# Sparse graph attention on one core: row diagonals by ScalarE, the even and odd sums added on TensorE, a shorter row chain, 16 narrow blocks by ScalarE

**Profile.** How to read it: one execution, slowest core, us unless ns; L and a number is a source line. 1 busy time by engine, 2 the same in 40 slices (tenths; PEclk the granted TensorE clock), 3 DMA queues, 4 the chain that set the end, 5 groups by cost and what they waited for, 6 DMA issues and landing times.

```text
span 1331.3 us, 22342 instructions
## 1 busy us (share of the span) xinstructions
PE 1132.7 (85%) x8986; PEld 459.3 (35%) x9026; DVE 1247.9 (94%) x1318; ACT 1065.6 (80%) x1084; POOL 197.5 (15%) x180
## 2 busy tenths in 40 slices
PE   2526777999899998999898989999899989998997
PEld 1412222333333333334333333333333334433333
DVE  5899999999999999999999999999999988998975
ACT  5867777888798898888888888889778776777865
POOL 0001111111111212012111112122101201120202
PEclk9858898999999999999999999999999999999999
DMA  9598776676666675666666676666555544442000
GB/s 259 219 351 288 287 282 232 235 254 228 227 226 228 241 270 199 227 239 227 236 239 230 226 267 222 216 239 239 208 190 182 171 170 138 177 166 106 11 1 9
DMA packets 55063, 278.28 MB, mean 209 GB/s; under 512 B 21168, under 2 KB 21168, under 8 KB 22192
## 3 DMA queue, kind: packets, MB, share of 16 engines
q1 hardware_dynamic: 53616, 272.66, 58.5%
q0 software_dynamic: 1344, 4.20, 1.0%
HBM read 274.74 MB, written 2.10 MB: 208 GB/s over the span
## 4 chain that ended last, share of the span: by engine, by line
DVE 39%; PE 33%; issue 19%; ACT 8%; DMA 1%; DVEq 0%; POOL 0%; SPq 0%; ACTq 0%; POOLq 0%
DVE dump L630 20%; DVE weights L675 16%; PE acc L863 15%; PE dens L880 9%; PE masked_ps L844 8%; ACT weights L445 4%; ACT codes L431 2%; PE aux L811 1%; ACT codes L399 1%; DMA adj_buf<-in_adj 1%; DVE chunk_max L630 0%; ACT s_rows L405 0%; PE aux L894 0%; DVE full_sums L687 0%; DVE var L568 0%
## 5 line engine op out<-in xcount | busy, mean ns | idle before, releaser
L445 ACT ACTIVATE weights<-weights,s_cols 128x1024 f32<-128x1024 f32 (+3 forms) x600 | 564.1, 963 | 188.2 <-DVE weights L675 183.5
L675 DVE SCALAR_TENSOR_TENSOR weights<-u_rows,v_cols,masked_ps 128x1024 f32<-128x1024 f32 (+3 forms) x600 | 604.8, 1047 | 49.7 <-PE masked_ps L844 43.5
L630 DVE CUSTOM_DVE_ANT_0 dump<-s_rows,codes 128x2048 uint8<-128x2048 bf16 x256 | 596.2, 2329 | 6.2 <-ACT codes L431 5.0
L863 PE MATMUL acc<-weights,ent 128*64 128x512 f32 (+1 forms) x2176 | 520.9, 592 | 53.7 <-ACT weights L445 43.5
L431 ACT ACTIVATE codes<-adj_buf 128x2048 fp8e4<-128x2048 int32 x200 | 378.9, 1897 | 10.6 <-DMA adj_buf<-in_adj 7.4
L844 PE MATMUL masked_ps<-shifts,codes 128*128 128x128 bf16 x4096 | 304.0, 223 | 82.8 <-DVE weights L675 58.7
L844 PEld LDWEIGHTS masked_ps<-shifts,codes 128*128 128x128 fp8e4 x4096 | 237.4, 99 | 356.3 <-DVE weights L675 226.6
L880 PE MATMUL dens<-weights,ones 128*32 128x512 f32 (+1 forms) x2176 | 291.6, 597 | 0.0
L863 PEld LDWEIGHTS acc<-weights,ent 128*64 128x64 f32 x2176 | 130.3, 138 | 241.4 <-issue 141.9
L312 POOL TENSOR_SCALAR codes<-adj_buf 128x2048 uint8<-128x2048 int32 x56 | 106.1, 1894 | 542.1 <-DVE chunk_max L630 370.4
L880 PEld LDWEIGHTS dens<-weights,ones 128*32 128x32 f32 x2176 | 43.4, 109 | 177.4 <-issue 173.2
(11 more groups left out here) (101 smaller groups left out, 294.2 us busy)
## 6 DMA issues: line engine op xcount, KB each, us to landing
adj_buf<-in_adj SPq DMA_DIRECT2D x256, 1024.0 KB, 4.8
ent<-in_L_gnn_entity_embs SPq DMA_DIRECT2D x4, 512.0 KB, 6.7
codes<-in_x SPq DMA_DIRECT2D x4, 512.0 KB, 9.5
x_tile<-in_x POOLq DMA_DIRECT2D x6, 256.0 KB, 6.2
out<-h_tile POOLq DMA_DIRECT2D x6, 256.0 KB, 5.0
x_tile<-in_x POOLq DMA_DIRECT2D x2, 128.0 KB, 4.4
out<-h_tile POOLq DMA_DIRECT2D x2, 128.0 KB, 3.9
x_tile<-in_x POOLq DMA_DIRECT2D x1, 192.0 KB, 6.0
```

What stands on the lines that cost most here:

```text
L445: nc.scalar.activation(weights[:, n, cols], weights[:, n, cols], ACT.Exp, bias=s2_cols[:, j:j + 1]).then_inc(weights_ready, 1)
L630: dve.tensor_tensor_reduce(out=dump[:, :], in0=s2_rows[:, c * CH:(c + 1) * CH], in1=codes[:, code_slot(g, c), k, :].bitcast(U8), scale=1.0 ...
L675: dve.scalar_tensor_tensor(out=weights[:, n, cols], in0=u_rows[:, g % 2, 0:w], scalar=v_cols[:, j:j + 1], in1=mask_slot(s), op0=ALU.max, o ...
L863: pe.matmul(acc[odd * F:(odd + 1) * F, w], ent[:, j + odd, 0:F], weights[:, n, cols.start + w.start:cols.start + w.stop], start=(j == 0), ...
```

**Starting point.**

- time, median of 3 runs: 1335.38 us (1334.55 to 1335.62)
- time of the profiled execution: 1333.43 us
- span of the profiled execution: 1331.3 us
- busy: VectorE (DVE): 1247.9 us (94%)
- busy: TensorE matmul (PE): 1132.7 us (85%)
- busy: ScalarE (ACT): 1065.6 us (80%)
- busy: GpSimd (POOL): 197.5 us (15%)
- HBM traffic: 278.28 MB moved by DMA, mean 209 GB/s

**Reference program.**

```python
h = jnp.maximum(_layernorm(x, axis=-1), 0.0)           # x: 8192 x 64, float32
Wh, We = h @ W, entity_embs @ W                        # entity_embs: 8192 x 64
scores = (Wh @ a1)[:, None] + (We @ a2)[None, :]       # 8192 x 8192
e = jnp.where(scores > 0, scores, 0.2 * scores)
e = jnp.where(adj > 0, e, -9e15)                       # adj: 8192 x 8192, int32
attention = softmax(e, axis=1)
return x + elu(attention @ entity_embs + h)
```

**Modification.** ScalarE makes the diagonals, one 128 x 128 copy with a per-row scale for each tile, in place of one VectorE product for each group. The even and the odd half of the feature sums are added by TensorE while it turns them, by a product with a 128 x 64 matrix that is two identities on top of each other; VectorE then only divides. The mean of the entities that a row without neighbours gets is added by GpSimd instead. The row chain of VectorE has one operation less. In the first group (4 tiles, blocks of 128 x 512) 16 of 64 steps go to ScalarE. The steps lag four behind the chunks instead of two, and the pieces of the finish are moved.

```diff
-    LAG = 2
+    LAG = 4
...
-    ON_ACT = tuple(2 * n + 1 for n in range(32) if n % 4 == 2)
+
+    ON_ACT = {8: tuple(range(5, 64, 8)), 4: tuple(range(3, 64, 4))}
...
         def on_act(s):
             g = s // NJ
-            return s % NJ in ON_ACT and SIZES[g] == GT and SIZES[g + 1] == GT
+            return g + 1 < NG and SIZES[g + 1] == GT and s % NJ in ON_ACT[SIZES[g]]
+
+        def swapped(s):
+
+            return on_act(s) and HALVES[s // NJ] == 2
...
-            return s + 2 if on_act(s) else s if s > 0 and on_act(s - 1) else s + 1
+            return s + 2 if swapped(s) else s if s > 0 and swapped(s - 1) else s + 1
...
+            pool.wait_ge(edges_ready, 2 + GT // 2)
+            pool.tensor_scalar(edge_least[:, :], edge_byte[:, :], 1.0, -0.5, ALU.mult, ALU.add).then_inc(edges_ready, 1)
+            pool.wait_ge(ident_step, 2)
+            pool.tensor_tensor(fold[:, :], ident[:, 0:F], ident[:, F:2 * F], ALU.add).then_inc(fold_ready, 1)
...
+                    pool.wait_ge(bare_known, g + 1)
                     if g > 0:
-                        pool.wait_ge(turn_taken, first_round[g])
+                        pool.wait_ge(h_step, 4 * g)
                     pool.tensor_tensor(bare_sums[:, 0:n, :],
-                                       ent_sum[:, :].rearrange("p (o f) -> p o f", o=1).to_broadcast([P, n, FA]),
+                                       ent_mean[:, 0:F].rearrange("p (o f) -> p o f", o=1).to_broadcast([P, n, F]),
                                        row_bare[:, g % 2, 0:n].rearrange("p (t o) -> p t o", o=1
-                                                                         ).to_broadcast([P, n, FA]),
+                                                                         ).to_broadcast([P, n, F]),
...
-                    pool.wait_ge(h_step, 3 * g + 3)
+                    pool.wait_ge(h_step, 4 * g + 3)
+                    pool.wait_ge(bare_ready, g + 1)
+                    pool.tensor_tensor(h, h, bare_sums[:, 0:n, :], ALU.add).then_inc(h_step, 1)
+                elif part == 5:
+                    pool.wait_ge(h_step, 4 * g + 4)
                     pool.wait_ge(y_ready, g + 1)
-                    pool.tensor_tensor(h, h, full_sums[:, 0:n, 0:F], ALU.add).then_inc(res_ready, 1)
-                elif part == 5:
+                    pool.tensor_tensor(h, h, y_tile[:, 0:n, :], ALU.add).then_inc(res_ready, 1)
...
-            PLACES = {4: 0, 8: 1, 12: 2, 16: 3, 32: 4, 40: 5, 44: 6, 48: 7, 52: 8, 58: 9}
+            PLACES = {4: 0, 8: 1, 12: 2, 16: 3, 20: 4, 28: 5, 36: 6, 40: 7, 44: 8, 48: 9, 52: 10}
...
-                nc.scalar.activation(ent_sum[:, :], ent_sum_ps, ACT.Copy).then_inc(ent_sum_copied, 1)
+                nc.scalar.activation(ent_mean[:, :], ent_sum_ps, ACT.Copy, scale=1.0 / M).then_inc(ent_sum_copied, 1)
...
+            def make_diagonals(g):
+                act.wait_ge(row_step, ROW_STEPS * (g + 1))
+                if g > 1:
+                    act.wait_ge(masked, NJ * (g - 1))
+                for k in range(SIZES[g]):
+                    last = nc.scalar.activation(shifts[:, g % 2, k, :], ident[:, :], ACT.Copy,
+                                                scale=row_shift[:, k:k + 1])
+                last.then_inc(shifts_ready, 1)
...
                         make_weights(s)
-                    if on_act(s + 2):
+                    if swapped(s + 2):
                         make_relu(s + 2)
+                    if on_act(s + 3) and not swapped(s + 3):
+                        make_relu(s + 3)
                     later(s)
+                if q + 1 in first_chunk:
+                    make_diagonals(chunks[q][0])
...
+                dve.wait_ge(edges_ready, 2 + GT // 2)
+                dve.tensor_scalar(edge_scaled[:, :], edge_byte[:, :], s2_scale[:, 0:1], None,
+                                  ALU.mult).then_inc(consts_ready, 1)
...
+                    dve.wait_ge(bare_ready, g - 1)
                 dve.tensor_reduce(code_max[:, 0:n], chunk_max[:, g % 2, 0:n, :], AX.X, ALU.max).then_inc(row_step, 1)
                 dve.wait_ge(row_step, done + 1)
                 if g == 0:
-                    dve.wait_ge(edges_ready, 2 + GT // 2)
-                kinds = slice(0, n) if g > 0 else slice(GT, GT + n)
-                dve.tensor_tensor(row_gap[:, 0:n], code_max[:, 0:n], edge_byte[:, kinds],
-                                  ALU.subtract).then_inc(row_step, 1)
+                    dve.wait_ge(consts_ready, 4)
+                dve.scalar_tensor_tensor(out=row_max[:, 0:n], in0=code_max[:, 0:n], scalar=s2_scale[:, 0:1],
+                                         in1=edge_scaled[:, kinds], op0=ALU.mult, op1=ALU.subtract
+                                         ).then_inc(row_step, 1)
+                dve.tensor_tensor(row_bare[:, g % 2, 0:n], code_max[:, 0:n], edge_least[:, kinds],
+                                  ALU.is_le).then_inc(bare_known, 1)
                 dve.wait_ge(row_step, done + 2)
-                dve.tensor_scalar(row_max[:, 0:n], row_gap[:, 0:n], s2_scale[:, 0:1], None,
-                                  ALU.mult).then_inc(row_step, 1)
-                dve.tensor_scalar(row_bare[:, g % 2, 0:n], row_gap[:, 0:n], -0.5, HUGE,
-                                  ALU.is_le, ALU.mult).then_inc(row_step, 1)
-                dve.wait_ge(row_step, done + 4)
                 dve.tensor_tensor(row_lin[:, 0:n], row_max[:, 0:n], s1x08[:, tiles], ALU.add).then_inc(row_step, 1)
-                dve.wait_ge(row_step, done + 5)
+                dve.wait_ge(row_step, done + 3)
                 dve.scalar_tensor_tensor(out=row_top[:, 0:n], in0=row_max[:, 0:n], scalar=SLOPE, in1=row_lin[:, 0:n],
                                          op0=ALU.mult, op1=ALU.max).then_inc(row_step, 1)
-                dve.wait_ge(row_step, done + 6)
+                dve.wait_ge(row_step, done + 4)
+                if g > 0:
+                    dve.wait_ge(shifts_ready, g)
                 dve.scalar_tensor_tensor(out=row_shift[:, 0:n], in0=row_top[:, 0:n], scalar=big[:, 0:1],
                                          in1=edge_sign[:, kinds], op0=ALU.subtract,
                                          op1=ALU.mult).then_inc(row_step, 1)
-                dve.wait_ge(row_step, done + 7)
-                dve.tensor_tensor(shifts[:, g % 2, 0:n, :],
-                                  ident[:, :].rearrange("p (o f) -> p o f", o=1).to_broadcast([P, n, P]),
-                                  row_shift[:, 0:n].rearrange("p (t o) -> p t o", o=1).to_broadcast([P, n, P]),
-                                  ALU.mult).then_inc(shifts_ready, 1)
...
-            def add_bare(g, r):
-
-                tiles = slice(half_tiles(g, r).start, half_tiles(g, r).stop)
-                turned = aux[:, 0:(tiles.stop - tiles.start) * P].rearrange("p (t f) -> p t f", f=P)
-                dve.wait_ge(sums_turned, first_round[g] + r + 1)
-                dve.wait_ge(bare_ready, g + 1)
...
+            def take_dens(g):
+                n, m, halves = SIZES[g], min(SIZES[g], FT), HALVES[g]
+                dve.wait_ge(sums_turned, 2 * g + 1)
+                parts = aux[:, 0:m * P].rearrange("p (t h k f) -> p h t k f", h=halves, k=4 // halves, f=32)[:, :, :, :, 0]
+                dve.tensor_reduce(den[:, 0:halves * m].rearrange("p (h t) -> p h t", h=halves), parts, AX.X,
+                                  ALU.add).then_inc(den_step, 1)
+                dve.wait_ge(den_step, 3 * g + 1)
+                dve.wait_ge(bare_known, g + 1)
+                dve.tensor_tensor(den[:, 0:n], den[:, 0:n], row_bare[:, g % 2, 0:n], ALU.add).then_inc(den_step, 1)
+                dve.wait_ge(den_step, 3 * g + 2)
+                dve.reciprocal(inv_den[:, 0:n], den[:, 0:n]).then_inc(den_step, 1)
+
...
+                dve.wait_ge(sums_turned, 2 * g + 2)
                 if g > 0:
                     dve.wait_ge(res_ready, g)
-                dve.tensor_tensor(full_sums[:, tiles, 0:F], turned[:, :, 0:F], bare_sums[:, tiles, 0:F],
-                                  ALU.add).then_inc(full_step, 1)
-                dve.wait_ge(full_step, first_full[g] + r + 1)
-                dve.tensor_tensor(full_sums[:, tiles, 0:F], turned[:, :, F:2 * F], full_sums[:, tiles, 0:F],
-                                  ALU.add).then_inc(turn_taken, 1)
-
...
-                dve.tensor_tensor(full_sums[:, 0:n, 0:F], full_sums[:, 0:n, 0:F],
+                dve.tensor_tensor(y_tile[:, 0:n, :], aux[:, 0:n * F].rearrange("p (t f) -> p t f", f=F),
                                   inv_den[:, 0:n].rearrange("p (t o) -> p t o", o=1).to_broadcast([P, n, F]),
                                   ALU.mult).then_inc(y_ready, 1)
...
             def later(s):
                 g, j = s // NJ - 1, s % NJ
-                if g < 0:
-                    return
-                for r in range(HALVES[g]):
-                    if j == 13 + 4 * r:
-                        add_bare(g, r)
-                if j == 13 + 4 * HALVES[g]:
```

(125 more changed lines are left out.)

8 lines of the change are left out of this document (3 added, 5 removed).

**After the run.** The kernel needs nearly the same time, 0.25% more.

The changed kernel takes 1338.42 us (median of 9, 1336.31 to 1341.28) against 1334.98 us: a ratio of 1.0025 (1.0015 to 1.0036), 3.4 us slower. The profiled execution took 1339.66 us, its span is 1337.9 us.

The account below looks back on a forecast made before the run. The prediction took VectorE to set the pace once the first row tiles are coded. Gains of 15 us (wide stages), 10 (first stage) and 3 (later stages) made 28 us gross; with 8 us lost to waits it gave 1315 us, between 1302 and 1331.

Parts of the forecast that it names:

- the lag of four steps: Steps four behind the chunks: hides the row chain, but packs each group's last four steps behind one chunk; no separate size.
- 8 us of extra waits: VectorE's waits for masks, 32 us in all before: 8 us of the gain was expected to become more such wait.
- the strongest counter-case: Nine group boundaries: four packed steps wait 3.6 us each for TensorE, 32 us, ending at 1340 us; slower by over 0.2%, 0.11.
- Work taken off VectorE should come back nearly one for one: Wide groups and narrow first stage: VectorE sets the pace, so its saved work shortens the time, 3.0 us per wide group.
- five such stages: Wide stages: diagonal product, four additions and one row-chain step leave VectorE, 3.0 us each, 15 us in all.
- The narrow blocks: First stage: 16 blocks of 0.74 us leave VectorE, 11 us, plus 1.5 us of diagonals and additions; counted as 10 us.
- The last four stages: Stages after the wide ones, not filled by VectorE (79.1 of 90 us, TensorE 83.9): 3 us from all of them.
- ScalarE's diagonals: Eight per wide group on ScalarE, each under 0.72 us, claimed to fit into its 21 idle us.

**Why the prediction was wrong.**

Forecast was 1315 us (1302 to 1331) with a chance of 0.82 of faster; measured is 1338.4 us, 3.4 us slower than before. A stage here runs from one group's row chain to the next one's, and a wide stage is one in which steps and chunks are both of eight-tile groups.

**The main cause is the lag of four steps.** With the lag put back to two and all else changed, the kernel takes 1324.0 us, 10.9 us below the kernel before; the lag of four adds 14.4 us to that and turns a gain into a loss. In the kernel before, the lag alone costs 24.7 us (1359.6). The forecast had it as a line that hides the row chain, and gave 8 us of extra waits to it and all else. That term was mis-sized, and its way of acting was wrong: I blamed the four steps packed behind one chunk, but with these spread over two chunks the kernel still takes 1336.1 us. So the strongest counter-case that I named, 1340 us by that bunch, was near the time for the wrong reason. 12.4 of the 14.3 us of span that the lag adds to the changed kernel lie in the last four stages, whose chunks are of six, four and two tiles or none. In the one before the last chunk, 4.3 us longer, ScalarE waits for slots of the code ring (8.3 us against 2.2 with the lag of two; in the kernel before 11.3 with the lag of four and 3.1 with its own), and exponentials that TensorE needs stand behind it. In the first of the four, 5.5 us longer, VectorE waits 5.1 us more for masks (16.0 against 10.9), and TensorE's clock was granted at half in two stretches in which eight feature sums took 3.3 instead of 1.94 us; TensorE is busy 4.0 us more there (132.0 against 128.0) than with the lag of two, where the clock stayed at 1.00. That the lag costs the time is shown; that it does so through the slots and the clock is read from the traces and was not tested. I had priced the lag by VectorE's and TensorE's pace and not asked what else waits for a step: the code slots.

**"Work taken off VectorE should come back nearly one for one" failed.** I read it from 143.7 busy us in 146. The work did go: 3.4 us of busy time less in a wide stage, where 3.0 was forecast. But five such stages were to give 15 us, and the four of them that can be measured alone gave none, with the lag of two either (587.1 us before, 590.0 after, 587.0 with the lag of two). Nor did it cost much to put work back: with the diagonals made by VectorE again it was busy 10.3 us more, and the kernel took 2.1 us longer. When VectorE was relieved further, by 10.4 us in a wide stage with the lag of two, the stage fell by 3.2 us and VectorE's idle time rose from 3.5 to 10.6 us, waiting for masks. Relieving TensorE by 7.3 us gave 0.3 us. So a busy share of 98% left room for about 3 us, not for one for one. What holds the stage at 143.6 us was not separated: there VectorE is idle 10.6 us, TensorE 10.4 (busy 133.22) and ScalarE 15.7 (busy 127.92), each for another's result, and ScalarE was relieved in no run. No compute engine waits for a transfer in that stage.

With the lag of two, part of the work also came back on VectorE itself, as longer scans for the row maximum; with the lag of four it did not. The scan's busy time in one wide stage of the kernel before, of the changed kernel, and of the changed kernel with the lag of two (stretch, busy us of VectorE in this line, clock, DMA share, GB/s):

```profile
499.00:645.80 146.80, 74.52 (x64) 0.99 0.67 234
```

```profile
491.80:639.00 147.20, 73.84 (x64) 1.00 0.65 233
```

```profile
492.40:639.20 146.80, 76.18 (x64) 1.00 0.66 233
```

And in the timeline of the last:

```profile
537.27 2.28 DVE L659 CUSTOM_DVE_ANT_0 dump<-s_rows,codes 128x2048 uint8<-128x2048 bf16 x1
...
541.57 1.28 POOL L360 TENSOR_TENSOR h_tile<-h_tile,bare_sums 128x512 f32<-128x512 f32 x1
541.87 3.13 DVE L659 CUSTOM_DVE_ANT_0 dump<-s_rows,codes 128x2048 uint8<-128x2048 bf16 x1
```

A scan takes 2.28 us, but 3.13 beside GpSimd's new addition of 1.28 us; another takes 3.10 beside an addition that the change moved right behind a code of GpSimd. With the lag of two, 1.7 us of the 2.8 us that were taken off (busy 1.1 us less in all, plus these 1.7) returned so, and the other 1.1 us became idle time. With the lag of four the scans met GpSimd less often and were 0.7 us shorter in all than before, so of the 3.4 us of busy time there too about 2.8 are work.

**The narrow blocks gave most of what was forecast.** 16 blocks of the first, four-tile group, moved to ScalarE, were to give 10 us of the first stage with the diagonals and additions saved there, and the first wide stage 3 us. The two together went from 262.8 to 255.0 us, 7.8 us; they are taken together because the gain shifts between them with the lag. ScalarE's two passes of 0.67 us for a block fitted. No run made this part of the change alone.

**The last four stages** were to give 3 us; together they took 11.3 us longer (392.0 to 403.3), and with the lag of two 1.1 us less than before (390.9). That is the lag again.

**ScalarE's diagonals** were rightly priced as small: 0.39 us each. With them back on VectorE the kernel takes 1340.5 us.

Still open: why the clock fell at the start of the first of the last four stages and not at every boundary where TensorE had waited as long (a wide stage of the changed kernel ran at 1.00 throughout), and which of the lag's waits started it. No run held the clock and varied the lag.

**What to carry to other kernels.**

A lag between two stages of a software pipeline also lengthens the life of every buffer that joins them: before raising it, look at which slot of which ring is freed by the lagging stage, and what stands behind the wait for it on an engine that works in order. A change that bundles several good parts with one such constant should be timed without it. In this kernel a busy share of 98% did not mean that what is taken off the engine comes back; take a few us off in a trial and see how much of it returns.

**What the hardware showed that was not expected.**

A VectorE scan that starts while GpSimd is at work is held until GpSimd has finished, and the trace books the wait as busy time. The timeline of the changed kernel, in the narrow stage:

```profile
121.44 2.27 DVE L659 CUSTOM_DVE_ANT_0 dump<-s_rows,codes 128x2048 uint8<-128x2048 bf16 x1
...
124.05 1.89 POOL L320 TENSOR_SCALAR codes<-adj_buf 128x2048 uint8<-128x2048 int32 x1 [12.40 <-DVE chunk_max L659]
124.31 3.78 DVE L659 CUSTOM_DVE_ANT_0 dump<-s_rows,codes 128x2048 uint8<-128x2048 bf16 x1
```

GpSimd's code runs from 124.05 to 125.94 us; the scan that starts at 124.31 takes 3.78 instead of 2.27 us, as if it began at about 125.8. This holds throughout the trace: 18 scans of the changed kernel start more than 0.2 us before the end of such a GpSimd instruction, each is longer than 2.28 us by the rest of that instruction less some 0.13 us, and no other scan takes over 2.35 us. Eight of them stand in the narrow stage, the one in which the four-tile group's steps run, and what they are longer makes up 12.2 of VectorE's 113.15 busy us there; in the kernel before it was 6.6 of 118.83. An exponent that starts in the middle of a code of GpSimd keeps its 1.28 us, in a later stage of the same kernel:

```profile
950.12 1.90 POOL L320 TENSOR_SCALAR codes<-adj_buf 128x2048 uint8<-128x2048 int32 x1 [22.84 <-DVE chunk_max L659]
951.41 1.28 DVE L703 SCALAR_TENSOR_TENSOR weights<-u_rows,v_cols,masked_ps 128x1024 f32<-128x1024 f32 x1 [1.62 <-PE masked_ps L846]
```

The scan reads two operands in SBUF, the exponent one in SBUF and one in PSUM. This agrees with the Trainium skill, page "SBUF — State Buffer", section "Who interferes with whom": a VectorE instruction with two SBUF inputs contends with a GpSimd instruction that reads SBUF, and one with at most one SBUF input, outside the two-port modes, does not.
